# An attention kernel's two half-masks: GpSimd's half starts only after VectorE's half of the same unit

**Profile.** How to read it: one execution, slowest core, us unless ns; L and a number is a source line. 1 busy time by engine, 2 the same in 40 slices (tenths; PEclk the granted TensorE clock), 3 DMA queues, 4 the chain that set the end, 5 groups by cost and what they waited for, 6 DMA issues and landing times. The chain is left out here.

```text
span 1352.5 us, 23502 instructions
## 1 busy us (share of the span) xinstructions
PE 1191.9 (88%) x7244; PEld 600.9 (44%) x7244; DVE 983.0 (73%) x2170; ACT 758.1 (56%) x1129; POOL 696.7 (52%) x464
## 2 busy tenths in 40 slices
PE   5599999999999999999999856999659999999995
PEld 2123233333323332333233314777536677677674
DVE  2588888888988888888888824555247777878762
ACT  2356675666666666656675524555246657557551
POOL 4257666676676676667766335555102233333342
PEclk9999999999999999999999977999879999999998
DMA  4815536534752555265435013222132232222210
GB/s 108 147 40 101 97 89 112 85 93 86 132 86 83 96 103 96 88 109 91 99 76 85 17 35 95 93 79 71 52 114 96 81 94 86 92 93 75 81 47 24
DMA packets 88186, 115.82 MB, mean 86 GB/s; under 512 B 9664, under 2 KB 61248, under 8 KB 88128
## 3 DMA queue, kind: packets, MB, share of 16 engines
q1 hardware_dynamic: 88128, 115.12, 38.0%
HBM read 81.54 MB, written 33.55 MB: 85 GB/s over the span
## 5 line engine op out<-in xcount | busy, mean ns | idle before, releaser
L295 POOL TENSOR_TENSOR masked_f<-probs_f,maskT_f 128x1024 f32<-128x1024 f32 x128 | 309.2, 2420 | 221.9 <-ACT probs_f L389 190.9
L484 DVE TENSOR_REDUCE row_max_f<-nat_ps_f 128x1 f32<-128x512 f32 x512 | 325.5, 681 | 70.5 <-PE nat_ps_f L675 68.8
L389 ACT ACTIVATE probs_f<-st_ps_f 128x1024 f32<-128x1024 f32 x256 | 251.3, 1023 | 91.4 <-PE st_ps_f L688 90.2
L515 DVE TENSOR_TENSOR masked_f<-probs_f,maskT_f 128x1024 f32<-128x1024 f32 x128 | 232.8, 1819 | 5.6 <-issue 3.3
L675 PE MATMUL nat_ps_f<-k_stack_f,q_stack_f 96*128 96x512 bf16 x512 | 174.1, 399 | 56.0 <-DVE row_max_f L484 34.7
L675 PEld LDWEIGHTS nat_ps_f<-k_stack_f,q_stack_f 96*128 96x128 bf16 x512 | 40.1, 98 | 243.6 <-DVE row_max_f L484 171.9
L705 PE MATMUL out_ps_f<-masked_f,v_stat_f 128*32 128x512 f32 x1024 | 142.9, 608 | 2.1 <-POOL masked_f L295 2.0
L705 PE MATMUL out_ps_f<-probs_f,v_stat_f 128*32 128x512 f32 x1024 | 139.6, 618 | 0.5
L688 PE MATMUL st_ps_f<-q_stack_f,k_stack_f 99*128 99x512 bf16 x512 | 134.4, 381 | 0.4
L277 POOL TENSOR_SCALAR adj_is_f<-adj_in_f 128x512 bf16<-128x512 int32 x64 | 124.2, 1942 | 4.9 <-DMA adj_in_f<-in_adj 4.9
L1598 DVE SCALAR_TENSOR_TENSOR g_tm<-g_a_ps,g_col,g_a 128x512 f32<-128x512 f32 x128 | 86.9, 742 | 25.4 <-ACT g_col L1424 17.2
(11 more groups left out here) (140 smaller groups left out, 1940.1 us busy)
## 6 DMA issues: line engine op xcount, KB each, us to landing
adj_in_f<-in_adj SPq DMA_DIRECT2D x16, 1024.0 KB, 5.6
g_neg<-neg SPq DMA_DIRECT2D x32, 512.0 KB, 3.4
part<-qk_part_f SPq DMA_DIRECT2D x16, 768.0 KB, 3.3
q_stack_f<-part SPq DMA_DIRECT2D x96, 128.0 KB, 6.4
k_stack_f<-part SPq DMA_DIRECT2D x96, 128.0 KB, 7.1
neg<-neg_out_f SPq DMA_DIRECT2D x16, 512.0 KB, 10.8
x_in_f<-in_x SPq DMA_DIRECT2D x16, 256.0 KB, 2.9
attn<-attn_sb_f SPq DMA_DIRECT2D x16, 256.0 KB, 2.1
```

Source lines behind the costliest of these rows:

```text
L295: nc.gpsimd.tensor_tensor(masked[:, u % 2, 2:4, :], probs[:, u % 2, 2:4, :], maskT[p][:, 0, u % CH, :].rearrange("p (a n) -> p a n", a=1). ...
L389: nc.scalar.activation(probs[:, u % 2, 2 * pair:2 * pair + 2, :], st_ps[:, 2 * pair:2 * pair + 2, :], ACT.Exp, scale=SCALE).then_inc(exp_d ...
L484: nc.vector.tensor_reduce(row_max[:, g, k // 2, c:c + 1], nat_ps[:, j, :], AX_X, ALU.max).then_inc(nat_used, 1)
L515: nc.vector.tensor_tensor(masked[:, slot, 2 * pair:2 * pair + 2, :], probs[:, u % 2, 2 * pair:2 * pair + 2, :], maskT[p][:, r, u % CH, :]. ...
```

**Timings so far.**

| | before |
|---|---|
| device time, median of 3 runs | 1349.72 us (1345.15 to 1354.04) |
| the profiled execution's own time | 1354.29 us |
| its span | 1352.5 us |
| TensorE matmul busy | 1191.9 us (88%) |
| VectorE busy | 983.0 us (73%) |
| ScalarE busy | 758.1 us (56%) |
| GpSimd busy | 696.7 us (52%) |

**Task.**

```python
q, k = heads(src @ Wq + bq), heads(src @ Wk + bk)
attn = softmax(q @ k.T / sqrt(16), axis=-1)
for r in range(4):
    v_r = heads(src @ Wv[r] + bv[r])
    out = out + (attn * (adj_matrix == r)) @ v_r
x = layernorm(src + out @ Wo + bo); x = layernorm(x + gelu(x @ W1 + b1) @ W2 + b2)
```

**Modification.** GpSimd's half of a unit's mask gets one more wait: VectorE's half of the same unit must be complete. `mask_done` is raised by one by each of VectorE's half-masks (`mask_unit`), so the new value is reached when VectorE has finished unit u of batch b. Nothing else changes.

```diff
@@ mask_pair(b, p, u, first), GpSimd
                 if not (first and u < 2):
                     pool.wait_ge(gathered, b * UNITS + u - 1)
                 pool.wait_ge(exp_done, (b * UNITS + u + 1) * 2)
+                pool.wait_ge(mask_done, b * UNITS + u + 1)
                 pool.wait_ge(mask_ready, (b + 1) * NMASK)
                 nc.gpsimd.tensor_tensor(
                     masked[:, u % 2, 2:4, :], probs[:, u % 2, 2:4, :],
```

**Forecast.** The prediction took TensorE, busy 305.83 of 330 us in the attention stage, to set the pace. Saving 0.5 us per batch over 16 batches, 8 us, gave 1349.7 - 8 = 1341.7, say 1342 us, between 1328 and 1353.

**Outcome.** The kernel now needs 1.4% less time.

| | before | after |
|---|---|---|
| device time, median (4 runs each) | 1348.93 us (1345.15 to 1354.04) | 1330.68 us (1329.68 to 1330.88) |
| ratio, with its 95% interval | | 0.9861 (0.9827 to 0.9894) |
| the profiled execution's own time, and its span | 1354.29, 1352.5 us | 1330.88, 1329.1 us |
| VectorE busy | 983.0 us | 948.8 us |
| GpSimd busy | 696.7 us | 631.5 us |

The account below looks back on a forecast made before the run.

Parts of the forecast that it names:

- The collision: Attention stage: VectorE's half-mask stalls while GpSimd's is under way; the wait frees 3.5 of 4.9 us per batch.
- The slack of GpSimd's half: Unit 4: GpSimd's later half ends at 371.4, the gather starts at 373.52, so about 2 us of slack.
- What reaches the end: Attention stage: little of VectorE's gain shows, as TensorE is nearly full; 0.5 us per batch, 8 us in all, ceiling 34.7.
- The strongest way to slower: Unit 2: GpSimd's later half and cast stall VectorE's splitting of the row maxima, up to 0.9 us per batch, 1364 us.
- The prediction's other sentence: Attention stage: VectorE holds TensorE up only where a bank of natural scores is not yet reduced, 34.7 us.

**Why the size was wrong and the mechanism right.**

**The main cause.** In units 1, 2 and 4 of nearly every batch GpSimd's half of the mask used to start shortly before VectorE's, and VectorE's half stalled behind it, with the reductions of the natural scores or the splitting of the row maxima queued behind that, which TensorE waits for. VectorE's half took 2.47, 2.45 and 1.95 us there in the mean of batches 1 to 14, and 1.21 us in each of the three after the change. (In unit 0 GpSimd's half was first too, but 2.6 us ahead, and mostly done in time.) With GpSimd made to wait in those three units alone the kernel took 1338.6 us against 1350.0 (ratio 0.9911, 0.9878 to 0.9945), and a batch in which TensorE kept its full clock 45.16 us against 46.07: 0.91 of the 1.03 us that the wait in all units saves per batch. With the order turned round, VectorE waiting for GpSimd, the halves don't collide either, and the kernel took 1554.8 us. So VectorE must go first. Below, a step is the time from TensorE's masked gather of one unit (its multiplication of the masked probabilities with their values) to that of the next; eight of them make a batch.

**The collision (right).** The prediction read from VectorE's half-mask, 1819 ns in the mean and 1.21 us where nothing was in its way, that it stalls while GpSimd's is under way, and took 3.5 us per batch, 56 us in all, to be freed by the wait. VectorE's group fell from 232.8 to 171.9 us, by 61. By the Trainium skill, SBUF — State Buffer, section "Who interferes with whom", a VectorE instruction with two inputs in SBUF contends with a GpSimd instruction that reads SBUF, and the first to issue blocks the other for its whole duration. For the two half-masks the trace agrees: in the first unit VectorE's took 2.73 us behind GpSimd's 2.12, and 1.22 with the wait. The same section of the Trainium skill has it that a VectorE reduction doesn't contend on this chip, and these took 673 to 693 ns, before and after.

**The slack of GpSimd's half (right).** The prediction had GpSimd's later half ready about 2 us ahead of the gather. In unit 4 it was 1.44 us, in the tightest unit, 7, 0.97 at the median, and TensorE's idle time that GpSimd's half-masks ended was 3.0 us in the whole run, against 2.0 before.

**What reaches the end (the step that failed).** The prediction put 0.5 us per batch, 8 us in all, through to the end, and gave most of its chance to a change within 1%. Measured were 1.03 us per batch at full clock, and 18.3 us in all. The time lay inside the range, 2.7 us above its lower end, but it was faster by more than 1%. The term was sized from one unit's two idle gaps of 0.21 us. Three things were left out:

- Idle gaps undercount. Unit 4's step alone fell by 0.54 us, where its two gaps made 0.42. Two natural scores back to back are busy for 0.60 us, as their records overlap; apart, they were 0.39, 0.21 idle and 0.39, so 0.99 in all. The loss is 0.39 us and shows 0.21 of idle time. In unit 4 the pair went from 0.99 to 0.86 us only, but its first score now starts 0.86 us behind the start of the transposed scores ahead of it, not 1.24: together 0.51 us, most of the 0.54.
- Units 1 and 2 had a gain of their own. The step behind unit 0 fell from 5.43 to 4.90 us, and the next rose by 0.18, so 0.35 together. Without the wait in unit 2 that gain is gone: with the wait in units 1 and 4 alone the two steps make 10.30 us, against 10.26 before and 9.91 with the change.
- The first unit and the clock. Behind the stall in the first unit of the first batch TensorE had half its clock for some microseconds, and the first masked gather came 2.7 us later than after the change. In one profiled execution each, the three kernels in which GpSimd waits in unit 0 had that gather at 68.97 to 69.15 us, and the four in which it doesn't, the one before among them, at 71.76 to 72.16. Further in, one profiled execution had 3 stretches of half clock before and 1 after. With the wait in units 1 and 4 alone a batch with such a stretch took 46.58 us and one without 45.55, so each cost about 1 us there. That the change makes such stretches rarer is not shown.

The rest of the steps add 0.12 us per batch: 5 to 6 rose by 0.28, 6 to 7 and 7 to 0 fell by 0.27 and 0.13. The 8 us between the wait in three units and in all can't be divided by these runs: the trace has 2.7 us in the first unit and 0.12 us in each batch, 2 us in all; the remainder, about 3, would fit the number of half-clock stretches, 5 and 1, but that is one execution of each, and the intervals of the two ratios overlap.

**The strongest way to slower (it came, and cost nothing on balance).** The prediction feared that GpSimd's later half would stall the splitting of the row maxima, by up to 0.9 us per batch. The stall came: its first step grew from 472 to 1050 ns, and TensorE's idle time ahead of turning (transposing) the maxima from 10.6 to 17.4 us. The prediction's other sentence, that VectorE holds TensorE up only at the natural scores, left these 10.6 us out. But without the wait the same time is lost elsewhere. In unit 2 the half-mask stalls instead, and the step is 5.36 us, not 5.01, if that unit and unit 6 are left out. In unit 6 the sum of the two steps concerned is 11.13 us with the wait or without. With the wait left out in these two units the kernel took 1341.7 us, against 1330.7 with it in all. Unit 6 before, then after:

```profile
382.98 0.89 PE L641 MATMUL nat_ps_f<-ident_b,max_part_f 128*3 128x128 bf16 x13 [0.38 <-DVE max_part_f L499]
...
387.72 0.39 PE L675 MATMUL nat_ps_f<-k_stack_f,q_stack_f 96*128 96x512 bf16 x1 [0.93 <-DVE row_max_f L484]
```
```profile
371.97 0.89 PE L642 MATMUL nat_ps_f<-ident_b,max_part_f 128*3 128x128 bf16 x13 [0.66 <-DVE max_part_f L500]
...
376.44 0.39 PE L676 MATMUL nat_ps_f<-k_stack_f,q_stack_f 96*128 96x512 bf16 x1 [0.66 <-DVE row_max_f L485]
```

TensorE waits 0.28 us more for the splitting and 0.27 us less for the reduction that follows.

**What to carry to other kernels.**

Where two engines stall each other, ask which of them has work queued behind the instruction that a third engine waits for, and let that one go first: the same separation of the two halves gave 1330.7 us in one order and 1554.8 in the other. Count what it brings from the step of the pacing engine, from one of its instructions to the same one a unit later, and not from idle gaps, which showed 0.21 us where 0.39 was lost. And take units that follow each other together: freeing one alone only moved the wait into the next.

**What the runs showed of the hardware.**

Behind some of VectorE's stalls TensorE's clock fell, which was a second loss; behind others like them it did not. With the wait in units 1 and 4 alone, two batches in a row have the same timeline up to a natural score in unit 7, with idle gaps of 0.92 and 0.93 us ahead of it; behind the first the clock fell to half, behind the second it did not. Busy time by engine from that score on, with the granted clock behind GpSimd's column:

```profile
383.50:387.50 4.00, 3.70 (x12) 0.53 (x12) 2.18 (x5) 1.63 (x2) 4.00 (x3) 0.57 0.56 182
430.20:434.20 4.00, 3.71 (x22) 1.01 (x23) 3.39 (x7) 1.95 (x3) 4.00 (x3) 1.00 0.55 181
```

In the same 4 us TensorE did 12 matmuls or 22, and the gap alone does not tell which.

GpSimd's cast did not hold VectorE up as its half-mask did. After the change, in unit 1:

```profile
383.69 1.49 POOL L277 TENSOR_SCALAR adj_is_f<-adj_in_f 128x512 bf16<-128x512 int32 x1
...
384.34 1.21 DVE L516 TENSOR_TENSOR masked_f<-probs_f,maskT_f 128x1024 f32<-128x1024 f32 x1
```

VectorE's half began 0.65 us into the cast and took its undisturbed 1.21 us. By the rule of the Trainium skill cited above (SBUF — State Buffer, "Who interferes with whom"), that the first to issue blocks the other for its whole duration, it would have waited until the end of the cast's recorded span, 385.18; here the measurement decides. Early in a cast it was held a little: before the change, halves that began 0.28 us into one took 1.40 us. The other way round the rule fits: before the change, all 30 casts that began while VectorE's half was under way took 2.46 us instead of about 1.5 and ended 1.35 us behind it.
